# Feed-forward integers stored as bytes, turned in 16-bit pairs and spread to bf16 by VectorE on the way out of PSUM

## The chip, the core and the metric

One NeuronCore of one Trainium2 chip. The metric is the device time of one execution in microseconds (us); less is better. The kernel before takes 1828.61 us, the median of three runs (1828.13 to 1829.11).

## What is computed

A gated cross-attention block and a feed-forward block with quantised weights and activations, each added to the residual. x is 32 x 224 x 512, the context 32 x 750 x 384, the hidden width is 2048.

```python
def act_quant(x):
    scale = 127.0 / jnp.clip(jnp.max(jnp.abs(x), axis=-1, keepdims=True), 1e-05)
    q = jnp.clip(jnp.round(x * scale), -128.0, 127.0) / scale
    ...
def bitlinear(x, w, b):
    xq = act_quant(rmsnorm(x))
    wq = weight_quant(w)
    return jnp.einsum('bsd,fd->bsf', xq, wq) + b
h = bitlinear(x, w1, b1)
h = jax.nn.gelu(h, approximate=False)
return bitlinear(h, w2, b2)
...
x = x + jnp.tanh(g_xattn[0]) * _L0_xattn_ref(_layernorm(x, axis=-1), ctx_768, mask_BxS_bk0, L0_xattn_Wq, L0_xattn_Wkv)
x = x + jnp.tanh(g_ffn[0]) * _L0_ffn_ref(_layernorm(x, axis=-1), L0_ffn_w1, L0_ffn_b1, L0_ffn_w2, L0_ffn_b2)
```

The quantised activations are whole numbers from -127 to 127, the quantised weights are -1, 0 and 1.

## The kernel before

The program has two stages. The first, to about 1372 us, is the attention, batch after batch. The second is the feed-forward: 56 steps (NT) of 128 rows each, s = 0 to 55. Steps 0 and 1 are interleaved with the last batch of the attention (`final`); steps 2 to 7 and 48 to 55 are written out, steps 8 to 47 run in a loop of eight steps per turn (`run_steps`). Each engine has its own instruction stream, in the order of its `step` function, and semaphores tie them together.

What one step does, engine by engine, in the order of each stream:

- **TensorE** (PE): the widening of step s, 16 matmuls of 512 columns in two halves (`widened`, L1686); the turning of the hidden integers of step s-2 (`turned_back`, L1708), 16 transposes of 128 x 128; the turning of the input integers of step s+1 (`inputs`, L1697), 4 transposes; the narrowing of step s-3 (`narrowed`, L1744), 16 matmuls of 512 columns. The widening waits until VectorE has copied the turned inputs.
- **VectorE** (DVE): the first half of the widening out of PSUM, with scale and bias (`widened`, L1250); the four small column operations of step s-1 that give the scale of its integers (`columns`, L1260 to L1266), which wait for a root from GpSimd; the second half of the widening (L1250); the two halves of the turned hidden integers of step s-2 out of PSUM to bf16 (L1302); the turned inputs of step s+1 out of PSUM (`inputs`, L1272); the largest magnitude of step s (`peak`, L1276), which waits for both gelu halves.
- **ScalarE** (ACT): gelu of both halves (L911), the integers of step s-1 (`integers`, L918), the squares of step s and their sum (`squares`, L927), the scaled result of step s-3 out of PSUM (L948).
- **GpSimd** (POOL): mean and root of the sum of squares (L712, L714), and the residual added to the result (L721).
- **SyncE** (SP): loads of xq (the input integers) and x1 (the residual), stores of the result.

Integers before: the hidden integers are float32 words `hq`, made by adding a constant that leaves the integer in the low 16 bits as a float16 near 1536. TensorE transposes these low halves as float16 (`low_halves`, 128 columns at a time), and VectorE subtracts 1536 (`HALF_BIAS`) on the way out of PSUM, float16 to bf16. The input integers `xq` are bf16 in memory and through the transpose.

Into steps 2 to 6, VectorE also does some work of the last two batches of the attention's output (`x1_moments`, L364 and L366; `x1_peak`, L387), and two more `x1_peak` in steps 48 and 49.

Of the kernel before, what the change touches and what calls it, by code (L numbers as in the profile page):

```python
# [5 lines left out]
F32, F32R = mybir.dt.float32, mybir.dt.float32r  # L6
BF16, F16 = mybir.dt.bfloat16, mybir.dt.float16
I32, U8 = mybir.dt.int32, mybir.dt.uint8
ALU = mybir.AluOpType
ACT = mybir.ActivationFunctionType  # L10
# [7 lines left out]
ROUND = 12582912.0  # L18

HALF_BIAS = 1536.0  # L20
ROUND_HALF = ROUND + 0x6600


def gated_cross_attention_bit_ffn(nc, x, ctx_t, mask_row, mask_col, g_xattn, g_ffn,
                                  wq_t, wkv_t, w1_t, b1, w2_t, b2, out):
    B, S, D = x.shape
# [24 lines left out]
    RING = 8  # L51
# [8 lines left out]
    with outer:  # L60
# [9 lines left out]
        x1_d = nc.dram_tensor("x1_rows", [ROWS, D + 1], F32, kind="Internal").ap()  # L70
        xq_d = nc.dram_tensor("xq_rows", [ROWS, D], BF16, kind="Internal").ap()
        x1_s = nc.dram_tensor("x1_slow", [ROWS, D + 1], F32, kind="Internal").ap()
        xq_s = nc.dram_tensor("xq_slow", [ROWS, D], BF16, kind="Internal").ap()
        x_flat = x.rearrange("b s d -> (b s) d")
# [8 lines left out]
        ident = sb("ident", [128, 128])  # L83
        ident_h = sb("ident_h", [128, 128], F16)
        ident_b = sb("ident_b", [128, 128], BF16)
        half = sb("half", [128, 1])
        round_col = sb("round_col", [128, 1])
        minus = sb("minus", [128, 1])
# [8 lines left out]
        f_x, f_c = sb("f_x", [PT, 2, D + 1]), sb("f_c", [PT, 2, D])  # L97
        f_q = sb("f_q", [PT, 2, D], BF16)
        f_stats, f_mv = sb("f_stats", [PT, 2, 6]), sb("f_mv", [PT, 2, 2])
# [15 lines left out]
        x1 = sb("x1", [128, RING, D + 1])  # L115
        xq = sb("xq", [128, 4, D], BF16)
        xq_t = sb("xq_t", [128, 2, DC * 128], BF16)
        hid = sb("hid", [128, 2, F])
        cols = sb("cols", [128, RING, 8])
        hq = sb("hq", [128, 2, F])  # L120
        hq_t = sb("hq_t", [128, 2, FC * 128], BF16)
        yo = sb("yo", [128, 2, D])
        held = lambda n: (4 * n + 31) // 32 * 32
        room = held(DC * D) + 2 * held(CC * 2 * D) + held(CC * M) + 2 * held(2 * CC * M)
        room -= held(F) + held(RING * (D + 1)) + held(2 * D) + held(DC * 128) + held(2 * F) + held(8 * RING)
        room -= held(2 * F) + held(FC * 128) + held(2 * D)
        spare = sb("spare", [128, room // 4])
# [43 lines left out]

        sets.append((two(cut(2 * (D + 1))), two(cut(2 * D)), two(cut(D).bitcast(BF16)), two(cut(12)), two(cut(4)), two(cut(16))))

# [20 lines left out]
        TURN, LAG = 2, 3  # L194
        halves = psum[:].bitcast(F16)
        ps_h = [banks[:, FU * i:FU * i + FU] for i in range(2)]
        ps_h_early = banks[:, 4 * BANK:4 * BANK + FU]
        ps_ht = [halves[:, 4 + g, :] for g in range(2)]
        ps_y = psum[:, 6, :]
        ps_y_end = [psum[:, i, :] for i in range(LAG)]  # L200
        ps_x = psum[:].bitcast(BF16)[:, 7, 0:DC * 128]
        ps_x_early = psum[:].bitcast(BF16)[:, 6, DC * 128:2 * DC * 128]
        EARLY = 2
# [142 lines left out]
        def run_steps(eng, step, first, end):  # L346
            for s in range(first, RING):
                step(s, s, 0)
            with eng.Fori(1, NT // RING - 1) as u:
                for j in range(RING):  # L350
                    step(eng.snap(u * RING + j), j, u)
            for s in range(NT - RING, end):
                step(s, s % RING, s // RING)

        def ring_at(j, u, lag, ring):
# [49 lines left out]
        with nc.Block() as block:  # L405
# [211 lines left out]
            def _(pool):  # L617
# [7 lines left out]
                pool.memset(half[:], -0.5).then_inc(a_const, 1)  # L625
                pool.memset(round_col[:], ROUND_HALF).then_inc(a_const, 1)
                pool.memset(ones[:], 1.0).then_inc(a_const, 1)
                pool.tensor_copy(ident_h[:], ident[:]).then_inc(a_const, 1)
                pool.tensor_copy(ident_b[:], ident[:]).then_inc(a_const, 1)
# [15 lines left out]

                pool.wait_ge(a_const, 7)
                rstd(last, 0)
# [110 lines left out]
            def _(act):  # L758
# [154 lines left out]
                def integers(s, j):  # L913
                    k = s - 1
                    if exists(k):
                        h, c = (j - 1) % 2, cols[:, (j - 1) % RING, :]
                        act.wait_ge(t_hs, k + 1)
                        act.activation(hq[:, h, :], hid[:, h, :], ACT.Identity, scale=c[:, HS:HS + 1],  # L918
                                       bias=round_col[:]).then_inc(t_hq, 1)

                def squares(s, j):
                    act.wait_ge(t_g, 2 * s + 2)
                    if exists(s - 1):
                        act.wait_ge(t_ss, s)
                    if exists(s - 2):
                        act.wait_ge(t_ht, 2 * (s - 2) + 2)
                    act.activation(hq[:, j % 2, 0:F // 2].bitcast(BF16), hid[:, j % 2, :], ACT.Square,  # L927
                                   accum_out=cols[:, j % RING, HSS:HSS + 1]).then_inc(t_ss, 1)
# [74 lines left out]
            def _(dve):  # L1003
# [266 lines left out]
                def inputs(k, j):  # L1270
                    dve.wait_ge(t_xt, k + 1)
                    dve.tensor_copy(xq_t[:, j % 2, :], ps_x_early if is_early(k - 1) else ps_x).then_inc(t_xe, 1)  # L1272

# [13 lines left out]
                def step(s, j, u):  # L1287
                    if exists(s):
                        widened(s, j, u, 0)
                    if is_step(s, EARLY):  # L1290
                        inputs(s + 1, j + 1)
                        widened(s, j, u, 1)
                    columns(s, j)
                    if exists(s) and not is_step(s, EARLY):
                        widened(s, j, u, 1)
                    k = s - TURN
                    if exists(k):
                        for g in range(2):
                            dve.wait_ge(t_ht, 2 * k + g + 1)
                            if exists(k - 2):  # L1300
                                dve.wait_ge(t_y, k - 1)
                            dve.tensor_scalar(hq_t[:, j % 2, FU * g:FU * g + FU], ps_ht[g], HALF_BIAS, 1.0,  # L1302
                                              ALU.subtract, ALU.mult).then_inc(t_hd, 1)
                    if exists(s + 1) and not is_step(s, EARLY):
                        inputs(s + 1, j + 1)
                    if exists(s):
                        peak(s, j)
                    if isinstance(s, int) and s >= NT:
                        finished(NT - LAG + s - NT)
                    for h in range(2):  # L1310
                        if is_step(s, 2 + h):
                            x1_moments(B - 2, h)
                        if is_step(s, 4 + h):
                            x1_peak(B - 2, h)
                        if is_step(s, 5 + h):
                            x1_moments(B - 1, h, main, 1)
                        if is_step(s, NT - RING + h):
                            x1_peak(B - 1, h, main, 1)
# [81 lines left out]
            def _(pe):  # L1400
# [269 lines left out]

                def low_halves(t, n):
                    return t.bitcast(F16).rearrange("p (n e) -> p n e", e=2)[:, 128 * n:128 * n + 128, 0]

                def widened(s, j, i):
# [15 lines left out]
                def inputs(k, j, u):  # L1690
                    slot, n = ring_at(j, u, 0, 4)
                    pe.wait_ge(b_xq[slot], 16 * n)
                    if exists(k - 1):
                        pe.wait_ge(t_xe, k)
                    out_ = ps_x_early if is_early(k - 1) else ps_x
                    for c in range(DC):
                        mm = pe.transpose(out_[:, 128 * c:128 * c + 128], xq[:, slot, 128 * c:128 * c + 128], ident_b[:])  # L1697
                    mm.then_inc(t_xt, 1)

                def turned_back(s, j):  # L1700
                    k = s - TURN
                    if exists(k):
                        pe.wait_ge(t_hq, k + 1)
                        for g in range(2):
                            if exists(k - 1):
                                pe.wait_ge(t_hd, 2 * (k - 1) + g + 1)
                            for c in range(FC // 2):
                                mm = pe.transpose(ps_ht[g][:, 128 * c:128 * c + 128],  # L1708
                                                  low_halves(hq[:, j % 2, :], FC // 2 * g + c), ident_h[:])
                            mm.then_inc(t_ht, 1)  # L1710
# [146 lines left out]
                slow_pe.each(B, slow_first, slow, slow_finish)  # L1857
                pe.wait_ge(a_const, 7)
                for b in range(-1, B - 1):
# [32 lines left out]
```

## Time and profile before

| | |
|---|---|
| median of three runs | 1828.61 us |
| the profiled execution | 1829.27 us |
| its span in the trace | 1827.5 us |
| feed-forward, first step written out for itself (step 2) to the end | about 1374 to 1827.5 us |

The profiled execution lies 0.66 us over the median; its span leaves out 1.8 us that lie around the program. The profile gives for each engine the busy time, and for each instruction its start and length. An instruction of VectorE may start some 0.08 us before the record of the one ahead of it ends, so sums over a stretch are made from start to start.

### The profile page before, as it was taken

How to read it: one execution, taken by the hardware profiler on the slowest of the kernel's cores; microseconds unless marked ns; L12 is line 12 of the kernel's file. 1: busy time of each engine (PE TensorE's matmuls, PEld its weight loads, DVE VectorE, ACT ScalarE, POOL GpSimd, SP SyncE). 2: the span in 40 equal slices, each digit the busy share in tenths (PEclk: the TensorE clock that was granted, in tenths of full speed). 3: DMA queues.
4: the chain of work that ended last, by engine and by line, in shares of the span. 5: the costliest groups of instructions: out<-in, count | busy, mean ns of one | idle time of the engine just before them, and what ended most of it. 6: DMA issues, size and time to landing. Idle time of an engine off the chain costs nothing.

```text
span 1827.5 us, 45446 instructions
## 1 busy us (share of the span) xinstructions
PE 1792.2 (98%) x16947; PEld 1386.1 (76%) x17007; DVE 1159.4 (63%) x2021; ACT 989.3 (54%) x1634; POOL 789.5 (43%) x1088
## 2 busy tenths in 40 slices
PE   6999999999999999999999999999988999999999
PEld 5888888888888888888888888888864455555544
DVE  3555656555555555555555555555569888888887
ACT  3444444444444444444444444444458888888886
POOL 1134444544434344666565555666445222222232
PEclk9999999999999999999999999999999999999999
DMA  4033222223223332222222233322133222222231
GB/s 162 16 99 106 79 81 76 81 78 93 76 81 108 88 100 76 81 76 81 82 90 76 81 107 92 97 76 76 51 108 102 87 74 85 81 77 86 75 114 47
DMA packets 83569, 155.38 MB, mean 85 GB/s; under 512 B 9676, under 2 KB 24012, under 8 KB 83292
## 3 DMA queue, kind: packets, MB, share of 16 engines
q1 hardware_dynamic: 83092, 152.89, 27.6%
q8 instruction: 124, 2.03, 0.5%
q10 hardware_dynamic: 328, 0.25, 0.1%
q14 instruction: 25, 0.20, 0.0%
HBM read 112.64 MB, written 40.46 MB: 84 GB/s over the span
## 4 chain that ended last, share of the span: by engine, by line
PE 89%; ACT 3%; issue 3%; DVE 2%; DMA 1%; POOL 1%; SPq 0%; ACTq 0%; POOLq 0%; DVEq 0%
PE psum L1437 23%; PE psum L1447 22%; PE psum L1467 9%; PE psum L1426 8%; PE psum L1686 7%; PE psum L1744 7%; PE psum L1476 5%; PE psum L1417 3%; PE psum L1708 2%; ACT hq L927 2%; DVE hid L1250 1%; DMA w_q<-in_wq_t 1%; PE psum L1484 1%; ACT hq L918 1%; PE psum L1488 1%
## 5 line engine op out<-in xcount | busy, mean ns | idle before, releaser
L806 ACT ACTIVATE prob<-psum,nmax 114x750 f32<-114x750 f32 x256 | 225.5, 885 | 264.5 <-DVE nmax L1051 264.0
L1056 DVE TENSOR_TENSOR k_l<-psum,k_h 128x376 fp32r<-128x376 f32 (+1 forms) x256 | 139.6, 545 | 306.7 <-ACT k_h L797 306.7
L797 ACT ACTIVATE k_h<-psum 128x376 fp32r<-128x376 f32 (+1 forms) x256 | 124.0, 484 | 307.0 <-PE psum L1437 306.9
L1437 PE MATMUL psum<-y_h,wkv_h 128*128 128x376 f32 (+1 forms) x768 | 278.8, 363 | 2.7 <-ACT xn_t L780 1.4
L1051 DVE TENSOR_REDUCE nmax<-psum 114x1 f32<-114x750 f32 x256 | 228.2, 933 | 77.3 <-PE psum L1426 75.3
L1437 PE MATMUL psum<-y_l,wkv_h 128*128 128x376 f32 (+1 forms) x768 | 255.8, 333 | 0.0
L1437 PE MATMUL psum<-y_h,wkv_l 128*128 128x376 f32 (+1 forms) x768 | 255.7, 333 | 0.0
L360 POOL TENSOR_TENSOR f_x<-f_c,f_x 112x512 f32<-112x512 f32 x62 | 74.2, 1198 | 373.0 <-DMA f_c<-vmean_rows 354.9
L1447 PE MATMUL psum<-wkv_h,y_h 128*125 128x512 f32 x573 | 235.2, 411 | 0.0
L1447 PE MATMUL psum<-wkv_l,y_h 128*125 128x512 f32 x573 | 225.7, 394 | 0.0
L1447 PE MATMUL psum<-wkv_h,y_l 128*125 128x512 f32 x573 | 225.0, 393 | 0.0
L1686 PE MATMUL psum<-w_q,xq_t 128*128 128x512 bf16 x891 | 203.7, 381 | 6.7 <-DVE xq_t L1272 4.5
L1744 PE MATMUL psum<-w_q,hq_t 128*128 128x512 bf16 x842 | 193.8, 379 | 4.4 <-ACT yo L948 1.6
L1467 PEld LDWEIGHTS psum<-ident,prob 114*125 114x125 f32 x1536 | 185.4, 188 | 8.6 <-ACT prob L806 1.4
L1467 PE MATMUL psum<-ident,prob 114*125 114x114 f32 x1536 | 188.2, 272 | 1.8 <-ACT prob L806 1.8
L1686 PEld LDWEIGHTS psum<-w_q,xq_t 128*128 128x128 bf16 x896 | 83.5, 98 | 121.9 <-issue 20.5
L911 ACT ACTIVATE hid<-hid,gelu_in 128x1024 f32<-128x1024 f32 x112 | 127.9, 1144 | 79.7 <-DVE hid L1250 79.7
L1437 PEld LDWEIGHTS psum<-y_h,wkv_h 128*128 128x128 f32 x768 | 144.4, 188 | 33.7 <-issue 17.7
L1065 DVE COPY prob_t<-psum 125x342 f32<-125x342 f32 x256 | 128.1, 511 | 65.6 <-PE psum L1467 57.9
L635 POOL TENSOR_TENSOR y_l<-y,y_h 128x750 fp32r<-128x750 f32 x93 | 151.2, 1656 | 26.4 <-ACT y_h L792 26.4
L1744 PEld LDWEIGHTS psum<-w_q,hq_t 128*128 128x128 bf16 x896 | 85.4, 98 | 94.5 <-ACT yo L948 1.6
L712 POOL TENSOR_SCALAR cols<-cols 128x1 f32<-128x1 f32 x56 | 10.8, 192 | 321.0 <-ACT hq L927 321.0
(147 smaller groups left out, 3339.3 us busy)
## 6 DMA issues: line engine op xcount, KB each, us to landing
y<-in_ctx_t SPq DMA_DIRECT2D x32, 1125.0 KB, 5.9
w_part<-in_w_t SPq DMA_DIRECT2D x32, 512.0 KB, 7.5
x<-x_rows SPq DMA_DIRECT2D x56, 256.5 KB, 2.7
out_rows<-yo SPq DMA_DIRECT2D x56, 256.0 KB, 2.0
x_rows<-f_x SPq DMA_DIRECT2D x62, 224.4 KB, 2.9
f_x<-in_x SPq DMA_DIRECT2D x62, 224.0 KB, 5.4
xq<-xq_rows SPq DMA_DIRECT2D x56, 128.0 KB, 2.2
f_c<-vmean_rows SPq DMA_DIRECT2D x31, 224.0 KB, 6.7
```

The costliest lines, as they stand in the source:

```text
L635: pool.tensor_tensor(y_l[:, slot, c, :], y[:, c, :], y_h[:, slot, c, :].bitcast(F32), ALU.subtract).then_inc(f.yl, 1)
L806: act.activation(prob[:, e, :], ps_score[e][0:RP], ACT.Exp, bias=nmax[:, i:i + 1], accum_out=den[:, i:i + 1]).then_inc(p.exp, 1)
L911: act.activation(seg, seg, ACT.Gelu, scale=gelu_in[:, 0:1]).then_inc(t_g, 1)
L1051: dve.tensor_reduce(nmax[:, i:i + 1], ps_score[e][0:RP], AX.X, ALU.max, negate=True).then_inc(p.max, 1)
L1056: dve.tensor_tensor(k_l[:, g, s0:s1], ps_proj[k_bank[par][g, hf]][:, 0:s1 - s0], k_h[:, g, s0:s1].bitcast(F32), ALU.subtract).then_inc(f.k ...
L1065: dve.tensor_copy(prob_t[:, g % 2, e, MH:MJ, :].rearrange("p j n -> p (j n)"), ps_pt[e][1]).then_inc(p.pd, 1)
L1426: mm = pe.matmul(ps_score[e][0:RP, s0:s1], qs[r, slot, g, :, :].rearrange("p e r -> p (e r)"), ks[r, g, s0:s1], start=(n == 0), stop=(n == 2))
L1437: mm = pe.matmul(out_, ws[:, c, w], ys[:, slot, c, s0:s1], start=(c == 0 and n == 0), stop=(c == CC - 1 and n == 2))
L1447: mm = pe.matmul(out_, ys[:, slot, c, mcols], ws[:, c, D:], start=(c == 0 and n == 0), stop=(c == CC - 1 and n == 2))
L1467: mm = pe.transpose(ps_pt[e][hf][:, RP * j:RP * j + RP], prob[:, e, MC * jj:MC * jj + MC], ident[0:RP, 0:RP])
L1686: mm = pe.matmul(out_[:, BANK * o:BANK * o + BANK], xq_t[:, j % 2, 128 * c:128 * c + 128], w1_q[:, c, at_:at_ + BANK], start=(c == 0), sto ...
L1744: mm = pe.matmul(ps_y_end[k - (NT - LAG)] if is_end(k) else ps_y, hq_t[:, (j - LAG) % 2, 128 * c:128 * c + 128], w2_q[:, c, :], start=(c = ...
```

## The change

The integers are bytes (int8), in memory too. Two neighbouring bytes are taken as one 16-bit word, and TensorE transposes words: 8 transposes instead of 16 for the hidden integers, 2 instead of 4 for the inputs. In PSUM each partition then holds pairs: the bytes of two integers whose rows must be told apart. VectorE copies the bytes out with a step of two bytes, first the even, then the odd ones of each chunk, and widens them to bf16. The rows of the weights are laid out on the host so that they fit this order (`by_pairs`). ScalarE writes the integers straight as int8 (`Copy` with a scale, in place of `Identity` with scale and constant). The squares get a tile of their own (`squared`); the wait that kept them off the integers still to be turned goes to the integers. In VectorE's stream the column operations stand behind both halves of the widening instead of between them. The lines below are the core; what is left out is declarations and the host's layout.

```diff
-        hq = sb("hq", [128, 2, F])
+        hq = sb("hq", [128, 2, F], I8)
+        squared = sb("squared", [128, F], BF16)
...
-        ps_ht = [halves[:, 4 + g, :] for g in range(2)]
+        ps_ht = [pairs[:, 4 + g, 0:FU // 2] for g in range(2)]
+        ps_hb = [bytes_[:, 4 + g, 0:FU] for g in range(2)]
...
+        def by_chunk(t):
+            return t.rearrange("p (c r e) -> p c e r", r=128, e=2)
+
+        def chunks(t):
+            return t.rearrange("p (c e r) -> p c e r", r=128, e=2)
...
                         act.wait_ge(t_hs, k + 1)
-                        act.activation(hq[:, h, :], hid[:, h, :], ACT.Identity, scale=c[:, HS:HS + 1],
-                                       bias=round_col[:]).then_inc(t_hq, 1)
+                        if exists(k - 2):
+                            act.wait_ge(t_ht, 2 * (k - 2) + 2)
+                        act.activation(hq[:, h, :], hid[:, h, :], ACT.Copy, scale=c[:, HS:HS + 1]).then_inc(t_hq, 1)
...
-                    if exists(s - 2):
-                        act.wait_ge(t_ht, 2 * (s - 2) + 2)
-                    act.activation(hq[:, j % 2, 0:F // 2].bitcast(BF16), hid[:, j % 2, :], ACT.Square,
+                    act.activation(squared[:], hid[:, j % 2, :], ACT.Square,
...
-                    dve.tensor_copy(xq_t[:, j % 2, :], ps_x_early if is_early(k - 1) else ps_x).then_inc(t_xe, 1)
+                    dve.tensor_copy(chunks(xq_t[:, j % 2, :]), by_chunk(ps_xb_early if is_early(k - 1) else ps_xb)).then_inc(t_xe, 1)
...
-                    columns(s, j)
                     if exists(s) and not is_step(s, EARLY):
                         widened(s, j, u, 1)
+                    columns(s, j)
...
-                            dve.tensor_scalar(hq_t[:, j % 2, FU * g:FU * g + FU], ps_ht[g], HALF_BIAS, 1.0,
-                                              ALU.subtract, ALU.mult).then_inc(t_hd, 1)
+                            dve.tensor_copy(chunks(hq_t[:, j % 2, FU * g:FU * g + FU]), by_chunk(ps_hb[g])).then_inc(t_hd, 1)
...
-                    for c in range(DC):
-                        mm = pe.transpose(out_[:, 128 * c:128 * c + 128], xq[:, slot, 128 * c:128 * c + 128], ident_b[:])
+                    for c in range(DC // 2):
+                        mm = pe.transpose(out_[:, 128 * c:128 * c + 128], xq[:, slot, 256 * c:256 * c + 256].bitcast(BF16), ident_b[:])
...
-                            for c in range(FC // 2):
-                                mm = pe.transpose(ps_ht[g][:, 128 * c:128 * c + 128],
-                                                  low_halves(hq[:, j % 2, :], FC // 2 * g + c), ident_h[:])
+                            for c in range(FC // 4):
+                                at_ = FU * g + 256 * c
+                                mm = pe.transpose(ps_ht[g][:, 128 * c:128 * c + 128], hq[:, j % 2, at_:at_ + 256].bitcast(BF16), ident_b[:])
```

## Rows read from the trace of the kernel before

**Rows 1.** The page's first part: busy time, share of the span, instructions, by engine.

```profile
PE 1792.2 (98%) x16947; PEld 1386.1 (76%) x17007; DVE 1159.4 (63%) x2021; ACT 989.3 (54%) x1634; POOL 789.5 (43%) x1088
```

**Rows 2.** Busy table of one stretch of the feed-forward loop: engines, clock, DMA, GB/s.

```profile
core 0: us, PE busy (x) PEld busy (x) DVE busy (x) ACT busy (x) POOL busy (x), PEclk, DMA share, GB/s
...
1500.00:1600.00 100.00, 99.29 (x623) 50.80 (x633) 84.52 (x123) 81.79 (x74) 22.69 (x36) 1.00 0.27 83
```

**Rows 3.** Timeline of all engines, one loop step: start, length, engine, line, operation [idle before].

```profile
1602.34 0.19 POOL L712 TENSOR_SCALAR cols<-cols 128x1 f32<-128x1 f32 x1 [6.26 <-ACT hq L927]
...
1603.20 0.21 DVE L1260 TENSOR_SCALAR cols<-cols 128x1 f32<-128x1 f32 x1 [1.20 <-POOL cols L714]
...
1605.26 1.15 ACT L911 ACTIVATE hid<-hid,gelu_in 128x1024 f32<-128x1024 f32 x1 [1.50 <-DVE hid L1250]
...
1606.32 2.08 ACT L918 ACTIVATE hq<-hid,round_col,cols 128x2048 f32<-128x2048 f32 x1
1606.34 0.41 DVE L1272 COPY xq_t<-psum 128x512 bf16<-128x512 bf16 x1
...
1606.88 3.62 PE L1686 MATMUL psum<-w_q,xq_t 128*128 128x512 bf16 x16
1608.30 1.89 ACT L927 ACTIVATE hq<-hid 128x2048 bf16<-128x2048 f32 x1
1608.87 1.27 DVE L1250 SCALAR_TENSOR_TENSOR hid<-psum,x,b_row 128x1024 f32<-128x1024 f32 x1
...
1610.35 1.06 PE L1708 MATMUL psum<-ident_h,hq 128*128 128x128 f16 x16
1610.48 0.19 POOL L712 TENSOR_SCALAR cols<-cols 128x1 f32<-128x1 f32 x1 [6.26 <-ACT hq L927]
...
1611.24 0.39 PE L1697 MATMUL psum<-ident_b,xq 128*128 128x128 bf16 x4
```

**Rows 4.** Timeline of VectorE alone, from the peak of step 5 to that of step 6.

```profile
1402.60 2.27 DVE L1276 TENSOR_REDUCE cols<-hid 128x1 f32<-128x2048 f32 x1
1404.80 0.68 DVE L364 BATCH_NORM_STATS2 v<-v 112x6 f32<-112x512 f32 x1
...
1406.22 1.27 DVE L1250 SCALAR_TENSOR_TENSOR hid<-psum,x,b_row 128x1024 f32<-128x1024 f32 x1
...
1408.09 1.27 DVE L1250 SCALAR_TENSOR_TENSOR hid<-psum,x,b_row 128x1024 f32<-128x1024 f32 x1
1409.28 1.28 DVE L1302 TENSOR_SCALAR hq_t<-psum 128x1024 bf16<-128x1024 f16 x2
1410.48 0.41 DVE L1272 COPY xq_t<-psum 128x512 bf16<-128x512 bf16 x1
1410.81 2.27 DVE L1276 TENSOR_REDUCE cols<-hid 128x1 f32<-128x2048 f32 x1
```

**Rows 5.** VectorE's groups over the span: shapes, count | busy us, mean ns | idle.

```profile
L1065 DVE COPY prob_t<-psum 125x342 f32<-125x342 f32 x256 | 128.1, 511 | 65.6 <-PE psum L1467 57.9
...
L1302 DVE TENSOR_SCALAR hq_t<-psum 128x1024 bf16<-128x1024 f16 x112 | 71.6, 680 | 1.2 <-PE psum L1708 1.2
...
L1061 DVE COPY v<-psum 125x512 f32<-125x512 f32 x96 | 66.4, 691 | 79.3 <-PE psum L1447 76.1
...
L1272 DVE COPY xq_t<-psum 128x512 bf16<-128x512 bf16 x56 | 23.1, 412 | 0.0
```

**Rows 6.** Timeline: a widening that VectorE did wait for.

```profile
1787.28 3.62 PE L1686 MATMUL psum<-w_q,xq_t 128*128 128x512 bf16 x16
...
1789.31 1.28 DVE L1250 SCALAR_TENSOR_TENSOR hid<-psum,x,b_row 128x1024 f32<-128x1024 f32 x1 [0.88 <-PE psum L1686]
```

**Rows 7.** Timeline of VectorE: the peaks of steps 2 and 7.

```profile
1378.70 2.28 DVE L1276 TENSOR_REDUCE cols<-hid 128x1 f32<-128x2048 f32 x1
...
1418.90 2.27 DVE L1276 TENSOR_REDUCE cols<-hid 128x1 f32<-128x2048 f32 x1
```

**Rows 8.** Timeline of the tail: peak of step 54, last half of the widening.

```profile
1802.31 2.27 DVE L1276 TENSOR_REDUCE cols<-hid 128x1 f32<-128x2048 f32 x1
...
1807.67 1.27 DVE L1250 SCALAR_TENSOR_TENSOR hid<-psum,x,b_row 128x1024 f32<-128x1024 f32 x1
```

More of the change, by code:

```diff
@@ L6 @@
 F32, F32R = mybir.dt.float32, mybir.dt.float32r
-BF16, F16 = mybir.dt.bfloat16, mybir.dt.float16
+BF16 = mybir.dt.bfloat16
 I32, U8 = mybir.dt.int32, mybir.dt.uint8
+I8 = mybir.dt.int8
 ALU = mybir.AluOpType
@@ L18 @@
 ROUND = 12582912.0
-HALF_BIAS = 1536.0
-ROUND_HALF = ROUND + 0x6600
 def gated_cross_attention_bit_ffn(nc, x, ctx_t, mask_row, mask_col, g_xattn, g_ffn,
@@ L70, in gated_cross_attention_bit_ffn @@
         x1_d = nc.dram_tensor("x1_rows", [ROWS, D + 1], F32, kind="Internal").ap()
-        xq_d = nc.dram_tensor("xq_rows", [ROWS, D], BF16, kind="Internal").ap()
+        xq_d = nc.dram_tensor("xq_rows", [ROWS, D], I8, kind="Internal").ap()
         x1_s = nc.dram_tensor("x1_slow", [ROWS, D + 1], F32, kind="Internal").ap()
-        xq_s = nc.dram_tensor("xq_slow", [ROWS, D], BF16, kind="Internal").ap()
+        xq_s = nc.dram_tensor("xq_slow", [ROWS, D], I8, kind="Internal").ap()
         x_flat = x.rearrange("b s d -> (b s) d")
@@ L83, in gated_cross_attention_bit_ffn @@
         ident = sb("ident", [128, 128])
-        ident_h = sb("ident_h", [128, 128], F16)
         ident_b = sb("ident_b", [128, 128], BF16)
         half = sb("half", [128, 1])
-        round_col = sb("round_col", [128, 1])
         minus = sb("minus", [128, 1])
@@ L97, in gated_cross_attention_bit_ffn @@
         f_x, f_c = sb("f_x", [PT, 2, D + 1]), sb("f_c", [PT, 2, D])
-        f_q = sb("f_q", [PT, 2, D], BF16)
+        f_q = sb("f_q", [PT, 2, D], I8)
         f_stats, f_mv = sb("f_stats", [PT, 2, 6]), sb("f_mv", [PT, 2, 2])
@@ L115, in gated_cross_attention_bit_ffn @@
         x1 = sb("x1", [128, RING, D + 1])
-        xq = sb("xq", [128, 4, D], BF16)
+        xq = sb("xq", [128, 4, D], I8)
         xq_t = sb("xq_t", [128, 2, DC * 128], BF16)
@@ L124, in gated_cross_attention_bit_ffn @@
         room = held(DC * D) + 2 * held(CC * 2 * D) + held(CC * M) + 2 * held(2 * CC * M)
-        room -= held(F) + held(RING * (D + 1)) + held(2 * D) + held(DC * 128) + held(2 * F) + held(8 * RING)
-        room -= held(2 * F) + held(FC * 128) + held(2 * D)
+        room -= held(F) + held(RING * (D + 1)) + held(D) + held(DC * 128) + held(2 * F) + held(8 * RING)
+        room -= 2 * held(F // 2) + held(FC * 128) + held(2 * D)
         spare = sb("spare", [128, room // 4])
@@ L170, in two @@
             return piece.rearrange("p (h n) -> p h n", h=2)
-        sets.append((two(cut(2 * (D + 1))), two(cut(2 * D)), two(cut(D).bitcast(BF16)), two(cut(12)), two(cut(4)), two(cut(16))))
+        sets.append((two(cut(2 * (D + 1))), two(cut(2 * D)), two(cut(D // 2).bitcast(I8)), two(cut(12)), two(cut(4)), two(cut(16))))
         stage = w_q[:].bitcast(F32)
@@ L194, in gated_cross_attention_bit_ffn @@
         TURN, LAG = 2, 3
-        halves = psum[:].bitcast(F16)
+        pairs = psum[:].bitcast(BF16)
+        bytes_ = psum[:].bitcast(I8)
         ps_h = [banks[:, FU * i:FU * i + FU] for i in range(2)]
         ps_h_early = banks[:, 4 * BANK:4 * BANK + FU]
-        ps_ht = [halves[:, 4 + g, :] for g in range(2)]
+        ps_ht = [pairs[:, 4 + g, 0:FU // 2] for g in range(2)]
+        ps_hb = [bytes_[:, 4 + g, 0:FU] for g in range(2)]
         ps_y = psum[:, 6, :]
         ps_y_end = [psum[:, i, :] for i in range(LAG)]
-        ps_x = psum[:].bitcast(BF16)[:, 7, 0:DC * 128]
-        ps_x_early = psum[:].bitcast(BF16)[:, 6, DC * 128:2 * DC * 128]
+        ps_x, ps_xb = pairs[:, 7, 0:D // 2], bytes_[:, 7, 0:D]
+        ps_x_early, ps_xb_early = pairs[:, 6, D:D + D // 2], bytes_[:, 6, 2 * D:3 * D]
         EARLY = 2
@@ L625, in _ @@
                 pool.memset(half[:], -0.5).then_inc(a_const, 1)
-                pool.memset(round_col[:], ROUND_HALF).then_inc(a_const, 1)
                 pool.memset(ones[:], 1.0).then_inc(a_const, 1)
-                pool.tensor_copy(ident_h[:], ident[:]).then_inc(a_const, 1)
                 pool.tensor_copy(ident_b[:], ident[:]).then_inc(a_const, 1)
@@ L644, in rstd @@
                     pool.sem_clear(own_var)
-                pool.wait_ge(a_const, 7)
+                pool.wait_ge(a_const, 5)
                 rstd(last, 0)
@@ L1669, in period @@
                         odd(b, t, has_part(b), projects_ahead(b))
-                def low_halves(t, n):
-                    return t.bitcast(F16).rearrange("p (n e) -> p n e", e=2)[:, 128 * n:128 * n + 128, 0]
                 def widened(s, j, i):
@@ L1857, in _ @@
                 slow_pe.each(B, slow_first, slow, slow_finish)
-                pe.wait_ge(a_const, 7)
+                pe.wait_ge(a_const, 5)
                 for b in range(-1, B - 1):
@@ L1872, with by_pairs @@
     from concourse.bass_utils import run_bass_kernel_spmd
+    def by_pairs(t):
+        return np.asarray(t).reshape(-1, 128, 2, t.shape[1]).transpose(0, 2, 1, 3).reshape(t.shape)
     mask = np.asarray(mask_BxS_bk0)
@@ L1880 @@
         g_xattn=g_xattn, g_ffn=g_ffn, wq_t=np.transpose(L0_xattn_Wq), wkv_t=np.transpose(L0_xattn_Wkv),
-        w1_t=np.transpose(L0_ffn_w1), b1=L0_ffn_b1, w2_t=np.transpose(L0_ffn_w2), b2=L0_ffn_b2)
+        w1_t=by_pairs(np.transpose(L0_ffn_w1)), b1=L0_ffn_b1, w2_t=by_pairs(np.transpose(L0_ffn_w2)), b2=L0_ffn_b2)
     nc = bacc.Bacc("TRN2", target_bir_lowering=False, num_devices=1)
```

## The prediction

> **What bounds the kernel now.** I read the busy shares first. Over the whole span TensorE is busy 98%, and VectorE, the next, 63% [rows 1]. That average hides two stages, so the second view is the busy table of a stretch of the feed-forward loop: TensorE 99.3%, VectorE 84.5%, ScalarE 81.8%, granted clock 1.00 [rows 2]. A busy TensorE is not proof that it is the limit, so the third view is the timeline of one step [rows 3], and the reader should walk round it. GpSimd's mean starts at 1602.34 and again at 1610.48: a step takes 8.14 us. TensorE's own work in it: the widening from 1606.88 to 1610.35 is 3.47 us for 16 matmuls of 512 columns, the narrowing has 16 of the same size, and the 16 transposes run from 1610.35 to 1611.24, 0.89 us or 56 ns each; the four input transposes cost 0.22 by that price. Sum 3.47 + 3.47 + 0.89 + 0.22 = 8.05 us of 8.14.
>
> There is a second ring of nearly the same length, and it runs through four engines: columns on VectorE (idle 1.20 us for GpSimd's root), second half of the widening, gelu on ScalarE (idle 1.50 us for VectorE), integers from 1606.32, squares from 1608.30, mean and root on GpSimd, columns again [rows 3]. So two limits lie together at 8.05 and 8.14 us, and VectorE, with 1.2 us idle in each step, is the engine that waits. The change shortens both rings and pays on VectorE; the question is what VectorE has to spare.
>
> VectorE's work without idle is read where it never waits: from the peak of step 5 to the peak of step 6 it runs through, 1402.60 to 1410.81 or 8.21 us, of which 1404.80 to 1406.22, 1.42 us, is work of the attention (one pair of moments, one peak) that other steps don't have. What is left is **6.79 us** [rows 4]. Against 8.14 it has 1.35 us to give in each step.
>
> **The change, part by part.**
>
> *Half the transposes.* 8 instead of 16 and 2 instead of 4, at 56 ns: 0.56 us a step off TensorE, which then needs 7.49 us. The change also gives TensorE nothing new to wait for.
>
> *Columns behind both halves.* This opens the ring through ScalarE: the second half no longer waits for GpSimd's root. Counted from the start of a step's first half: the second half ends at 2.4 us, gelu at 3.6, the integers (1.98, from 1606.32 to 1608.30) at 5.6, the squares (1.89 plus reading the sum) at 7.7, mean and root some 0.8 later at 8.5. The columns that want the root come up in the next step at about 2.4 + 8.2 = 10.6. They have 2 us to spare, so the idle 1.20 goes [rows 3]. The four small operations cost the same in either place. Behind them now wait the copies of the hidden integers and, through these, only a narrowing one step later.
>
> *The hidden integers as bytes.* Two copies of 1024 elements per step, today float16 to bf16, 680 ns each [rows 5]. No row shows VectorE reading bytes, or reading with a step, out of PSUM. The nearest rows are the copies of float32 out of PSUM: 511 ns for 342 elements, 691 for 512, so 1.06 ns for each element more and 691 + 512 x 1.06 = 1.23 us for 1024 [rows 5]. The 16-bit copies go at (680 - 412) / 512 = 0.52 ns an element, twice as fast, and they are the only ones out of PSUM with 16 bits on both sides. The low end of the price is therefore no change (680 ns), the high end at full rate for one element at a time is the widening itself, 1.19 us from start to start for 1024 [rows 4] against 0.60 today (two in 1.20), +0.59. I take the float32 price, +0.55 each, since bytes are the one operand here that isn't 16 bits wide on the reading side; +0.53 is its low end. The cheap end is a rival below.
>
> The Trainium skill, "VectorE: DVE Perf Modes", section "What auto-detection actually checks", says that out of PSUM two elements a cycle need every tensor to be 16-bit with unit step. That speaks against this change, and the float rows agree with it (half the rate of the 16-bit ones); no run here shows it for bytes. By that page's cycle table, 120 cycles and one for each element out of PSUM, a copy of 1024 would be an estimated 1.19 us, and the sum below 2 us smaller.
>
> *The input integers as bytes.* One copy of 512: 412 ns today, 691 as float32 [rows 5]: +0.28, ends 0 and 0.30.
>
> *ScalarE.* Integers without a constant, into bytes, and squares into their own tile: same element counts, 2.08 and 1.89 us [rows 3]; price between -0.1 and +0.1 each, taken as nothing, covered by 18% idle on ScalarE [rows 2]. The wait moved to the integers asks for transposes of two steps earlier, long done; gelu and squares stand behind it and lose nothing. GpSimd writes bytes instead of bf16 in the attention stage and is 43% busy [rows 1]; the loads of xq are halved; taken as nothing, -0.5 to +0.5 us in all.
>
> *The sum for a loop step.* VectorE: 6.79 + 2 x 0.55 + 0.28 = **8.17 us**, without idle; ends 6.79 + 2 x 0.53 + 0.27 = 8.12 and 6.79 + 2 x 0.59 + 0.30 = 8.27. TensorE 7.49. So VectorE takes over as the limit at almost exactly today's 8.14, and what TensorE is spared becomes its idle time. One thing decides hundredths: the inputs' copy ends at 1606.75, the widening starts 0.13 later and VectorE's next first half 1.99 after that, just when the peak is through [rows 3]; where VectorE did have to wait it was 2.03 [rows 6]. So 0 to 0.05 us a step may be added; I leave it in the range.
>
> *Where the idle was already used.* Steps in which VectorE has the attention's work to do have no 1.35 us to give, so there the whole price shows. From the peak of step 2 to that of step 7 the trace has 40.20 us [rows 7]; in these five steps lie four pairs of moments and two peaks of the attention, 2 x 1.42 + 2 x 0.87 = 4.6 us by [rows 4]. After: 5 x 8.17 + 4.6 = 45.4, so **+5.2 us**. Step 2 itself, where VectorE also runs in a row: +1.4. Three input copies in the last attention batch, on which TensorE waits: 0 to 0.28 each, +0.5. Two peaks in steps 48 and 49, 0.6 each, now uncovered: +1.2. The 47 other steps: 47 x 0.03 = +1.4.
>
> *The tail.* The last half of the widening starts 5.36 us after the peak of step 54 [rows 8]; without the columns ahead of it 2.20 + 1.19 = 3.39 by [rows 4], 2 us earlier, and the last gelu and squares with it. The two last copies, each pair 1.1 us longer, stand between the last integers and the last narrowing. I take -0.9, ends -2 and 0.
>
> Together 5.2 + 1.4 + 0.5 + 1.2 + 1.4 - 0.9 = **+8.8 us**. On the profiled execution, 1829.27, that is 1838.1; that execution lies 0.66 over the median, so the median should come to **1837.4 us**. With the ends of the byte price and the wait of 0.05 the case runs from 1834 (53 steps at 8.12) to 1846.
>
> **The rivals.**
>
> *Bytes move as fast as 16-bit words (faster).* If a copy of bytes stays at 680 ns, VectorE stays at 6.79 us, and TensorE sets the step at 7.5. 47 steps x 0.64 = 30 us, and 1.6 in the five early steps (33.95 + 4.6 against 40.2): about 1797; with 0.1 us a step of semaphore time, 1801. It decides as soon as the copy is under about 1.0 us (two of 1.0 and an input copy of 0.55 make 7.6). For it: both sides are narrower than float32. Against it: every float32 copy goes at half the rate. Chance 0.14.
>
> *The same, lost in the noise.* As forecast, but with the low price, no added wait and a tail that gives back 2 us: 1828 to 1832. A measurement of this kernel can tell about 0.2%, 3.7 us, from no change. Chance 0.14.
>
> *VectorE, without idle, collects other waits.* With nothing to spare, each late semaphore shows: the first half behind TensorE, the turn of the loop. At 0.2 us a step more it is 54 x 0.2 = 11 us, 1848. For it: the 0.04 between 1.99 and 2.03 us is all the room there is. Chance 0.12.
>
> *Reading with a step of two bytes costs double.* Then a copy takes some 2.2 us from start to start and a step 10.9: +2.7 x 54, about 1980. No row shows a step out of PSUM. Chance 0.04. That the columns still wait for the root, so that the order does nothing, I give 0.02, because of the 2 us counted above.
>
> **How the numbers follow.** Forecast 0.54 beyond the bound of 0.2%, the same 0.14, other waits 0.12, doubled reads 0.04, idle kept 0.02, fast bytes 0.14. Slower by over 0.2%: 0.54 + 0.12 + 0.04 + 0.02 = 0.72. Within: 0.14. Faster: 0.14. The range 1828 to 1850 holds the forecast, the same and the other waits, 0.80, and leaves out fast bytes on the one side and doubled reads on the other.
>
> **What would show it.** Right: VectorE's busy share in the loop rises from 84% to 97% or more, TensorE's falls to about 92%, the byte copies read 1.2 us and the input copies 0.69, the columns wait for nothing, a step is 8.1 to 8.25 us, and the five early steps take some 45 us. Wrong: copies under 1.0 us, with TensorE still at 99% and a step of 7.5 us (the fast rival); or copies of 1.2 us with VectorE idle in front of its first half, named as waiting for TensorE (other waits).

## The result: 36 us slower, where 9 were forecast

| kernel | median us | ratio to the kernel before, 95% interval | mean step in the loop, us |
|---|---|---|---|
| before | 1828.5 | | 8.15 |
| changed | 1864.9 (1864.4 to 1866.4) | 1.0200 (1.0183 to 1.0218) | 8.71 |

The mean step is the distance between GpSimd's means of two successive steps, over some 30 steps between 1440 and 1700 us; it takes in the turns of the loop, where two of eight steps of the changed kernel are longer by 0.1 us. The profiled execution of the changed kernel spans 1864.6 us, 37.1 more than that of the kernel before. The direction was right, the size was not: the time lies outside the range of 1828 to 1850.

The first view is the busy table of the changed kernel, same stretch and columns as [rows 2].

```profile
1500.00:1600.00 100.00, 87.38 (x480) 41.88 (x489) 93.94 (x116) 75.28 (x69) 22.67 (x36) 1.00 0.22 68
```

TensorE fell from 99.3% to 87.4%: it is no longer the limit. But VectorE stands at 93.9% and not at the 97% or more that the forecast wanted: it has taken over, and it still idles 6% of a step. What for, the list of waits in the loop says (who waits for whom: us in total, times, longest):

```profile
ACT hid L914 <- DVE hid L1252: 71.9, 70, 1.6
...
PE psum L1684 <- DVE xq_t L1274: 37.4, 34, 1.3
DVE hid L1252 <- PE psum L1684: 14.5, 35, 0.4
```

Two engines wait for each other. TensorE waits for VectorE's copy of the turned inputs, and VectorE waits for TensorE's widening. In the kernel before, VectorE waited for GpSimd at the columns [rows 3]; that wait is gone. The timeline of one step, VectorE and TensorE (columns as in [rows 3]):

```profile
1603.11 2.28 DVE L1278 TENSOR_REDUCE cols<-hid 128x1 f32<-128x2048 f32 x1
...
1603.55 3.40 PE L1684 MATMUL psum<-w_q,xq_t 128*128 128x512 bf16 x15 [1.26 <-DVE xq_t L1274]
...
1605.30 1.28 DVE L1252 SCALAR_TENSOR_TENSOR hid<-psum,x,b_row 128x1024 f32<-128x1024 f32 x1
...
1606.79 0.61 PE L1707 MATMUL psum<-ident_b,hq 128*128 128x128 bf16 x8
1606.99 1.28 DVE L1252 SCALAR_TENSOR_TENSOR hid<-psum,x,b_row 128x1024 f32<-128x1024 f32 x1 [0.41 <-PE psum L1684]
...
1608.19 0.20 DVE L1262 TENSOR_SCALAR cols<-cols 128x1 f32<-128x1 f32 x1
...
1608.91 2.36 DVE L1304 CAST hq_t<-psum 128x1024 bf16<-128x1024 int8 x2
1611.19 0.68 DVE L1274 CAST xq_t<-psum 128x512 bf16<-128x512 int8 x1
...
1611.79 2.28 DVE L1278 TENSOR_REDUCE cols<-hid 128x1 f32<-128x2048 f32 x1
```

From peak to peak it is 8.68 us. The two halves of the widening start 1.69 us apart; without a wait they start 1.19 apart (the 1.27 us record less its overlap, as in [rows 4]). So **0.50 us** is lost in front of the second half. The rest, 8.18, is VectorE's work, and the forecast had 8.17 for it.

Last, the prices, from the groups of VectorE in the loop (shapes, count | busy us, mean ns | idle):

```profile
L1304 DVE CAST hq_t<-psum 128x1024 bf16<-128x1024 int8 x73 | 86.0, 1220 | 0.5
...
L1274 DVE CAST xq_t<-psum 128x512 bf16<-128x512 int8 x37 | 25.2, 681 | 0.0
```

1.22 and 0.68 us, where [rows 5] had given 1.23 and 0.69. The copies cost what they were said to cost.

### The profile page after: what moved, and what is told of

The parts are those of the page before. It is cut to its first block, busy times and chain, and to the rows that moved or that the text cites. A ratio compares the mean times of both kernels' runs of the same rounds, so it can differ in the third digit from the quotient of the medians.

```text
span 1864.6 us, 44335 instructions
## 1 busy us (share of the span) xinstructions
PE 1770.2 (95%) x16396; PEld 1357.7 (73%) x16447; DVE 1234.4 (66%) x2021; ACT 989.2 (53%) x1634; POOL 789.5 (42%) x1086
## 4 chain that ended last, share of the span: by engine, by line
PE 81%; DVE 10%; issue 7%; ACT 1%; DMA 1%; DVEq 0%; ACTq 0%; SPq 0%; POOL 0%; POOLq 0%
PE psum L1438 23%; PE psum L1448 21%; PE psum L1684 9%; PE psum L1468 9%; PE psum L1427 8%; PE psum L1477 5%; DVE hq_t L1304 4%; PE psum L1418 3%; DVE xq_t L1274 2%; DVE hid L1252 1%; DVE cols L1278 1%; PE psum L1485 1%; DMA w_q<-in_wq_t 1%; DVE cols L1262 1%; PE psum L1489 1%
## 5 line engine op out<-in xcount | busy, mean ns | idle before, releaser
L1742 PE MATMUL psum<-w_q,hq_t 128*128 128x512 bf16 x871 | 200.3, 381 | 2.1 <-DVE hq_t L1304 0.6
L1252 DVE SCALAR_TENSOR_TENSOR hid<-psum,x,b_row 128x1024 f32<-128x1024 f32 x112 | 142.7, 1279 | 20.2 <-PE psum L1684 20.2
```

The source lines that it names most:

```text
L1252: dve.scalar_tensor_tensor(out=hid[:, j % 2, at_], in0=ps_h_early if is_early(s) else ps_h[i], scalar=x1[:, slot, D:D + 1], in1=b1_row[:, ...
L1742: mm = pe.matmul(ps_y_end[k - (NT - LAG)] if is_end(k) else ps_y, hq_t[:, (j - LAG) % 2, 128 * c:128 * c + 128], w2_q[:, c, :], start=(c = ...
```

## The theories

**A, lost cover.** TensorE makes the second half 8 matmuls after the first, half of the 3.47 us for 16, 1.73 us, by [rows 3]. VectorE needs 1.19 us for the first half. Before, the four column operations (0.68 us) and their wait stood between, and 1.19 + 0.68 = 1.87 covered 1.73. With the columns gone VectorE arrives half a microsecond early, and since the byte copies have used up its room, that half microsecond is added to the step.

**B, the bytes.** VectorE's and TensorE's work with bytes takes 8.68 us in whatever order; the wait is only where the surplus shows.

**C, the ring.** The ring through ScalarE and GpSimd is what matters, and the order of the columns counts for that alone.

## The experiments

**The columns back between the halves.** All else as in the changed kernel.

```diff
+                    columns(s, j)
                     if exists(s) and not is_step(s, EARLY):
                         widened(s, j, u, 1)
-                    columns(s, j)
```

> The changed kernel with one part undone: the columns stand again between the two halves of the widening. Theory A (lost cover): in the changed kernel VectorE comes to the second half 1.19 us after the first, TensorE delivers it 1.69 us after, and 0.50 us is lost in each of some 46 steps; four column operations of 0.68 us in between cover that. VectorE's work alone is then the step: 8.19 us instead of 8.68. Expected 1838 to 1843 us, second half with no wait for TensorE. Theory B (the bytes themselves: VectorE's and TensorE's work with bytes takes 8.68 us in whatever order): 1862 to 1867. Theory C (the columns between the halves close the ring through ScalarE and GpSimd again, and it costs more than the cover gives): above 1850, with the columns waiting for GpSimd.

Measured: **1837.6 us**, 0.4 below the range of theory A, ratio 1.0048 (1.0031 to 1.0065), 8.18 us a step. Its timeline of VectorE:

```profile
1602.28 1.27 DVE L1252 SCALAR_TENSOR_TENSOR hid<-psum,x,b_row 128x1024 f32<-128x1024 f32 x1
1603.47 0.20 DVE L1262 TENSOR_SCALAR cols<-cols 128x1 f32<-128x1 f32 x1
...
1604.20 1.28 DVE L1252 SCALAR_TENSOR_TENSOR hid<-psum,x,b_row 128x1024 f32<-128x1024 f32 x1
1605.40 2.35 DVE L1304 CAST hq_t<-psum 128x1024 bf16<-128x1024 int8 x2
```

VectorE waits nowhere in these rows. This is the byte change without the move, and 27 of the 36 us are gone with one moved line. B falls. C falls too in this kernel: no wait for GpSimd's root shows, so the ring is shorter than 8.18 us and costs nothing.

**The move alone, on the kernel before.** Integers stay float16.

```diff
-                    columns(s, j)
                     if exists(s) and not is_step(s, EARLY):
                         widened(s, j, u, 1)
+                    columns(s, j)
```

> The kernel before with only the columns moved behind both halves; integers stay float16. Theory A: the second half is held for TensorE by up to 0.50 us here too, but VectorE has 1.35 us to spare in a step, so nothing is lost; the ring through GpSimd is opened and TensorE's 8.05 us sets the step: 1821 to 1829 us. Rival (the hold adds to every step, whatever room there is): 1850 or more. Rival (the ring was no limit): 1828 to 1830.

Measured: **1821.1 us**, ratio 0.9957 (0.9940 to 0.9974), 8.03 us a step: faster than the kernel before. Its busy table, two halves in its timeline, and the wait in its list:

```profile
1500.00:1600.00 100.00, 100.00 (x643) 52.67 (x642) 86.81 (x124) 84.66 (x76) 23.11 (x38) 1.00 0.26 81
```

```profile
1607.33 1.28 DVE L1250 SCALAR_TENSOR_TENSOR hid<-psum,x,b_row 128x1024 f32<-128x1024 f32 x1 [0.55 <-PE psum L1686]
...
1609.05 1.28 DVE L1250 SCALAR_TENSOR_TENSOR hid<-psum,x,b_row 128x1024 f32<-128x1024 f32 x1 [0.44 <-PE psum L1686]
```

```profile
DVE hid L1250 <- PE psum L1686: 36.9, 76, 0.6
```

The same wait is there, twice in a step, and costs nothing: VectorE, busy 86.8%, has room for it, and TensorE is at work without a gap (100.0% of the stretch from 1500 to 1600). So the move opens the ring and is worth 7.5 us as long as VectorE is not the limit. It is the same line that costs 27 us when VectorE is.

**Inputs copied first.** The columns stay behind both halves; VectorE copies the turned inputs ahead of the hidden integers, so TensorE starts the next widening some 2.3 us earlier in VectorE's row.

```diff
                     columns(s, j)
+                    if exists(s + 1) and not is_step(s, EARLY):
+                        inputs(s + 1, j + 1)
                     k = s - TURN
...
-                    if exists(s + 1) and not is_step(s, EARLY):
-                        inputs(s + 1, j + 1)
```

> The changed kernel with only the order of VectorE's copies changed: the input integers are copied ahead of the two copies of the hidden integers, so that TensorE starts the next widening some 2.3 us earlier against VectorE. Columns stay behind both halves. Theory A: the second half is ready long before VectorE comes to it, no hold, a step of 8.19 us: 1838 to 1843 us. Theory B (bytes cost 8.68 us in whatever order): 1862 to 1867.

Measured: **1840.0 us**, ratio 1.0059 (1.0043 to 1.0076), 8.18 us a step. Its VectorE runs the two halves as one merged piece, with no wait named:

```profile
1607.25 2.28 DVE L1278 TENSOR_REDUCE cols<-hid 128x1 f32<-128x2048 f32 x1
1609.44 2.46 DVE L1252 SCALAR_TENSOR_TENSOR hid<-psum,x,b_row 128x1024 f32<-128x1024 f32 x2
```

The cover is lost here as in the changed kernel, but there is nothing left to cover. Two different edits that remove the same wait give the same step.

**A later second half.** The other direction: TensorE's transposes are put between the halves of the widening, which adds no work and delays the second half by 0.45 us.

```diff
                         widened(s, j, 0)
+                        if s_in_loop(s):
+                            turned_back(s, j)
                         widened(s, j, 1)
-                    turned_back(s, j)
+                    if not (exists(s) and s_in_loop(s)):
+                        turned_back(s, j)
```

> The changed kernel with TensorE's 8 transposes of the hidden integers moved between the two halves of the widening (steps 3 to 55), which delays the second half by 8 x 56 ns = 0.45 us and changes no amount of work. Theory A (VectorE pays for each 0.1 us by which the second half comes late): the hold grows from 0.50 to 0.95 us, a step to 9.1 us: 1883 to 1892 us. Theory B (byte work alone sets 8.68 us): 1863 to 1867.

Measured: **1884.4 us**, ratio 1.0301 (1.0284 to 1.0318), 9.15 us a step.

```profile
1603.50 1.27 DVE L1255 SCALAR_TENSOR_TENSOR hid<-psum,x,b_row 128x1024 f32<-128x1024 f32 x1
1605.64 1.28 DVE L1255 SCALAR_TENSOR_TENSOR hid<-psum,x,b_row 128x1024 f32<-128x1024 f32 x1 [0.86 <-PE psum L1687]
```

The halves start 2.14 us apart instead of 1.69: 0.45 us, and the step grew by 0.44. VectorE pays in full for each part of a microsecond by which the second half is late.

**Bytes for the hidden integers alone.** Inputs stay bf16, with four transposes and a 16-bit copy (the core of the diff; the declarations and the host's layout of the first weight follow it).

```diff
-                    dve.tensor_copy(chunks(xq_t[:, j % 2, :]), by_chunk(ps_xb_early if is_early(k - 1) else ps_xb)).then_inc(t_xe, 1)
+                    dve.tensor_copy(xq_t[:, j % 2, :], ps_x_early if is_early(k - 1) else ps_x).then_inc(t_xe, 1)
...
-                    for c in range(DC // 2):
-                        mm = pe.transpose(out_[:, 128 * c:128 * c + 128], xq[:, slot, 256 * c:256 * c + 256].bitcast(BF16), ident_b[:])
+                    for c in range(DC):
+                        mm = pe.transpose(out_[:, 128 * c:128 * c + 128], xq[:, slot, 128 * c:128 * c + 128], ident_b[:])
```

> The changed kernel with bytes for the hidden integers alone: the input integers stay bf16, four transposes and a 16-bit copy, as in the kernel before. Columns behind both halves. Theory A: VectorE's row is shorter by 0.27 us (a copy of 0.41 instead of 0.68) and the hold in front of the second half stays at 0.50: a step of 8.41 us, 1848 to 1853 us. Rival (the hold hangs on the input bytes): 8.0 to 8.15 us a step, 1825 to 1832.

Measured: **1849.4 us**, ratio 1.0111 (1.0094 to 1.0127), 8.44 us a step: 0.27 less than the changed kernel, which is the input copy's price, with the wait of 0.41 still named in front of the second half. TensorE's two extra transposes cost nothing.

```profile
1605.32 1.28 DVE L1252 SCALAR_TENSOR_TENSOR hid<-psum,x,b_row 128x1024 f32<-128x1024 f32 x1 [0.41 <-PE psum L1684]
```

**16-bit words out of PSUM.** The two hidden copies read 1024 contiguous 16-bit words instead of bytes with a step; the rest, the late second half included, is as in the changed kernel. This kernel leaves out the separating of the bytes, so it says something of the time alone.

```diff
-                            dve.tensor_copy(chunks(hq_t[:, j % 2, FU * g:FU * g + FU]), by_chunk(ps_hb[g])).then_inc(t_hd, 1)
+                            dve.tensor_copy(hq_t[:, j % 2, FU * g:FU * g + FU], psum[:].bitcast(mybir.dt.int16)[:, 4 + g, 0:FU]).then_inc(t_hd, 1)
```

> The changed kernel, but VectorE copies the hidden integers out of PSUM as 1024 contiguous 16-bit words each, not as bytes with a step: the hidden integers are then not the right ones, all else is as in the changed kernel, hold included. If a 16-bit copy costs 0.68 us and not 1.22, theory A gives VectorE 8.19 - 1.08 + 0.50 = 7.6 us against TensorE's 7.5, and the hold costs little: 1800 to 1812 us. That would say that the lost cover costs only because the byte copies had used up VectorE's room. If the copy of 16-bit integers also goes one at a time (1.22 us): 1862 to 1867. If the hold costs 0.5 us whatever the room: over 1820.

Measured: **1805.1 us**, ratio 0.9871 (0.9855 to 0.9888), 7.64 us a step. The copy's group and the second half:

```profile
L1304 DVE CAST hq_t<-psum 128x1024 bf16<-128x1024 int16 x79 | 50.9, 686 | 0.5
```

```profile
1606.22 1.27 DVE L1252 SCALAR_TENSOR_TENSOR hid<-psum,x,b_row 128x1024 f32<-128x1024 f32 x1
1607.92 1.28 DVE L1252 SCALAR_TENSOR_TENSOR hid<-psum,x,b_row 128x1024 f32<-128x1024 f32 x1 [0.43 <-PE psum L1684]
```

686 ns against 1220: this is the forecast's fast rival, had it been true (it gave 1801). The wait of 0.43 us is still there, and the step is VectorE's 8.18 - 2 x 0.54 + 0.50 = 7.60, close to TensorE's 7.5. The change as a whole would be 24 us faster than the kernel before (1829.2 beside this run), then, if the hidden copies cost no more than they did. That is not the halved transposes' worth alone: the moved columns are in it, and the dearer input copies. The copy differs from the changed kernel's in two things, words for bytes and no step; which of the two makes it cheap, this run doesn't tell.

**Input copies on ScalarE.** From step 4 on, behind the second gelu; columns stay behind both halves.

```diff
+                def inputs(k, j):
+                    act.wait_ge(t_xt, k + 1)
+                    act.activation(chunks(xq_t[:, j % 2, :]), by_chunk(ps_xb), ACT.Copy).then_inc(t_xe, 1)
...
                         gelu(s, j, 1)
+                    if exists(s + 1) and not is_step(s, EARLY):
+                        inputs(s + 1, j + 1)
...
-                    if exists(s + 1) and not is_step(s, EARLY):
-                        inputs(s + 1, j + 1)
```

> The changed kernel with the copies of the input integers (from step 4 on) on ScalarE, behind the second gelu, and not on VectorE. VectorE's work falls to 8.19 - 0.60 = 7.59 us, TensorE's is 7.49, ScalarE's about 7.0. Theory A: the next widening no longer hangs on VectorE's row, the hold goes, and a step takes 7.6 to 7.7 us: 1800 to 1812 us, faster than the kernel before. Theory B (VectorE loses 0.5 us a step to bytes in whatever order): 8.1 us a step, 1830 to 1836. Rival (the copy now comes too late on ScalarE, and TensorE waits for it): over 7.9 us a step, 1820 or more, with TensorE named as waiting for ScalarE.

Measured: **1808.2 us**, ratio 0.9886 (0.9869 to 0.9902), 7.60 us a step: 20 us faster than the kernel before, 57 faster than the changed one. Busy table and the copy in its new place:

```profile
1500.00:1600.00 100.00, 99.85 (x553) 48.30 (x552) 98.92 (x120) 94.02 (x94) 24.46 (x39) 1.00 0.25 79
```

```profile
1606.82 0.58 ACT L918 ACTIVATE xq_t<-psum 128x512 bf16<-128x512 int8 x1
```

TensorE 99.9%, VectorE 98.9%, ScalarE 94.0%: three engines are nearly full at once. The widening now starts when ScalarE is done and not when VectorE is, VectorE's list of waits is empty in the loop, and VectorE's row is 0.60 us shorter.

**The same with the columns between the halves.** The last kernel, and the order of the columns as in the first experiment.

> Input copies on ScalarE as in the run that did so, but the columns between the two halves again. Theory (the ring): columns, second half, gelu, input copy, integers, squares, mean and root, columns is 8.05 us without the copy and about 8.55 with it, and it sets the step, though no engine has that much work: 1845 to 1855 us, with VectorE's columns waiting for GpSimd. Rival (the order doesn't matter once VectorE is relieved): 1806 to 1812.

Measured: **1851.0 us**, ratio 1.0118 (1.0101 to 1.0135), 8.53 us a step. No engine has that much work (VectorE is busy 88.9%, TensorE 90.6%); the list of waits names the ring:

```profile
DVE cols L1268 <- POOL cols L717: 29.9, 35, 0.9
PE psum L1688 <- ACT xq_t L918: 23.5, 36, 0.8
```

So theory C was not idle talk. Here the ring columns, second half, gelu, input copy, integers, squares, root, columns is the longest thing, 8.53 us against a reckoned 8.55, and the move of the columns is worth 43 us. One line is worth +27 us, -7.5 us or -43 us, depending on which ring is the longest at the time.

The wait of the changed kernel closes a ring too, through two engines, and the rows allow it to be added up (the sums were made after the runs). From one copy of the turned inputs (1602.51) it goes through the whole widening to the second half (1606.99), the columns, the two hidden copies, and the next copy of the inputs (1611.19): 8.68 us. The peak and the first half are not in it, since they run while TensorE is widening. VectorE's own work is 8.18 us, and the longer of the two sets the step. From peak to peak, away from the turns of the loop, the reckoning gives each run: transposes between the halves 8.68 + 0.45 = 9.13 (measured 9.12), hidden bytes alone 8.68 - 0.27 = 8.41 (8.41), 16-bit copies 8.68 - 1.08 = 7.60 (7.61). With the columns between the halves the ring is 8.68 - 0.72 = 7.96 us, with the inputs first 8.68 - 2.28 = 6.40, and VectorE's 8.18 sets the step (8.18 in both). With the move alone it is 8.68 - 1.08 - 0.27 = 7.33, less than TensorE's 8.05 (8.02), which fits the wait being free there.

## Where the prediction was right and where it failed

By the peaks of VectorE, the 37.1 us of the span lie as follows (the first peak of each stretch in the kernel before is in [rows 7] and [rows 8]; in the changed kernel they start at 1382.00, 1428.84 and 1837.70):

| stretch | measured | forecast |
|---|---|---|
| to the peak of step 2 | +3.3 | +1.9 |
| peak of step 2 to step 7 | +6.6 | +5.2 |
| peak of step 7 to step 54 | +25.5 | +2.6 |
| from there to the end | +1.7 | -0.9 |

*Right:* the price of the byte copies (1.22 and 0.68 us), with no charge for the step of two bytes beyond the rate of float32 words (bytes without a step were not measured), VectorE's work per step (8.18 against 8.17), TensorE's fall below the limit, the end of the wait at the columns, ScalarE with room to spare (integers 1.99 us instead of 2.08). The step that the sum described was measured too: it is that of the first experiment, 8.18 us, and of the run with the inputs first. The first experiment's 1837.6 us, where the sum said 1837.4, is closer than its parts, and that is luck: in the order of the table, its profiled execution has +2.8, +6.7, +1.6 and -0.2 us, and it lies 2.5 us over the median.

*The step that failed* is "Columns behind both halves". It took from the move only what it opens, the ring, and charged nothing for what it leaves uncovered: "the second half ends at 2.4 us", which is twice 1.19 without a wait, and "the four small operations cost the same in either place". They do within 0.04 us, but in the old place they covered TensorE's second half. The trace of before had all that was needed: 16 matmuls in 3.47 us, so 1.73 us between the halves, against 1.19 us from one half to the next instruction [rows 3, 4]. I checked the meeting with TensorE at the first half alone, found hundredths there ("0 to 0.05 us a step"), and gave other waits 0.2 us and a chance of 0.12. The wait was 0.50 us. It also let "what TensorE is spared" become idle time without asking where in the step that falls: it falls ahead of the widening, which waits some 1.1 us in each step for the copied inputs (37.4 us in 34 waits), and so the widening can't run ahead of VectorE. In the stretch from step 7 to 54 the trace names VectorE's wait 45 times:

```profile
DVE hid L1252 <- PE psum L1684: 18.3, 45, 0.4
```

With the overlap of some 0.08 us that each wait also destroys and the list leaves out, these 18.3 us are about 22 of the 22.9 that this stretch has over the forecast. The first experiment, without the wait, takes 385.1 us (1428.38 to 1813.43) for the same stretch where the changed kernel takes 408.9. The move's sign was right for the kernel before (the second experiment), and wrong for the kernel that the bytes make of it.

*Right once more:* the attention's extra work in steps 48 and 49 was charged in full, 0.6 us each on top of 8.17. From peak to peak these steps take 8.77 us (1785.74 to 1794.51). Their neighbours, without that work, take 8.60: the extra work stands between peak and first half, and so TensorE has both halves ready when VectorE comes, and the two run on without a wait. It covers, as the columns did.

```profile
1785.74 2.28 DVE L1278 TENSOR_REDUCE cols<-hid 128x1 f32<-128x2048 f32 x1
1787.94 0.68 DVE L392 TENSOR_REDUCE v<-v 112x1 f32<-112x512 f32 x1
1788.53 2.47 DVE L1252 SCALAR_TENSOR_TENSOR hid<-psum,x,b_row 128x1024 f32<-128x1024 f32 x2
...
1794.51 2.28 DVE L1278 TENSOR_REDUCE cols<-hid 128x1 f32<-128x2048 f32 x1
```

*An error of the sum:* a copy of 1.19 us instead of 1.23 was said to make it 2 us smaller; 54 steps of two copies make 54 x 2 x 0.04 = 4.3 us.

*The two ends:* TensorE's granted clock fell at two places that cost time. The widening of step 4, after 3.95 us without a matmul, takes 5.31 us instead of 3.6 [rows 3]; the last narrowings, after two waits of 1.19 and 0.66 us, take 8.20 us. First the matmuls, then the busy tables of the two stretches, columns as in [rows 2]; the clock column reads 0.72 and 0.83 of the higher level, 2.4 GHz, a mixture with the lower, 1.2 GHz:

```profile
1391.19 5.31 PE L1684 MATMUL psum<-w_q,xq_t 128*128 128x512 bf16 x16 [3.95 <-DVE xq_t L1274]
```

```profile
1853.01 8.20 PE L1742 MATMUL psum<-w_q,hq_t 128*128 128x512 bf16 x31 [0.22 <-issue]
```

```profile
1391.00:1397.00 6.00, 5.80 (x26) 2.66 (x28) 4.85 (x6) 3.17 (x4) 3.98 (x8) 0.72 0.16 54
...
1853.00:1861.00 8.00, 7.99 (x31) 3.28 (x30) 3.76 (x4) 0.00 (x0) 0.00 (x0) 0.83 0.26 98
```

At step 4 VectorE is held for 0.51 and 0.61 us in front of the two halves, 1.1 of the 1.4 us by which the early steps missed. The run with the inputs first bears this out: there the widening of step 4 comes after 1.71 us without a matmul, runs at a granted clock of 1.00, and the five early steps take 45.4 us, the forecast's number.

```profile
1388.74 3.63 PE L1684 MATMUL psum<-w_q,xq_t 128*128 128x512 bf16 x16 [1.71 <-DVE xq_t L1274]
```

In the kernel before, the last narrowings are one row of 6.85 us at a clock of 1.00, so their slowness is 1.4 of the 2.6 us by which the tail missed. It can't be put down to the two waits ahead of them: the first experiment has the same two waits, and its last narrowings run at a clock of 1.00.

```profile
1827.46 0.40 PE L1707 MATMUL psum<-ident_b,hq 128*128 128x128 bf16 x4 [0.66 <-DVE hq_t L1304]
1827.69 7.32 PE L1742 MATMUL psum<-w_q,hq_t 128*128 128x512 bf16 x32
```

The other 1.2 us of the tail were not followed up. What made the clock fall stays open. The idle time just ahead doesn't settle it: after the same 3.53 us without a matmul, the widening of step 3 takes 3.63 us in the first experiment and 5.31 in the run with the input copies on ScalarE.

Before the peak of step 2 the changed kernel is 1.4 us over the forecast. Step 2 itself came as said (8.12 us from peak to peak instead of 6.79, +1.3 where +1.4 was forecast). The rest lies ahead of the peak of step 1, which starts at 1373.88 instead of 1371.91; in the other runs with bytes it starts anywhere between 1371.2 and 1375.4, and with the move alone at 1374.1, so no cause in the change is shown for it.

## What to carry to other kernels

An instruction that you move away may have been covering the time that another engine needs: before you book the gain of opening one ring, list for each instruction that then follows directly when its input is ready and how long its new predecessor takes. Two pieces of one result that are produced 1.73 us apart can't be consumed 1.19 us apart; something must stand between them, or the producer must start earlier. And a wait is only worth as much as the waiting engine lacks room: the same 0.5 us was free with VectorE at 87%, and cost 27 us when VectorE was the limit. When two engines wait for each other, add up the ring that their waits close: the step is the longest of that ring and of each engine's own work. So weigh a move in the kernel that the other edits make, not in the one before.

## What the runs showed of the hardware

VectorE reads bytes with a step of two out of PSUM at the rate of float32 words: 1220 ns for 1024 into bf16 and 681 for 512, where 512 float32 words take 691 [rows 5]; 1024 contiguous 16-bit words take 686. Whether it is the byte or the step that holds the copy at the lower rate, no run tells. ScalarE does the same copy of 512 bytes in 0.58 us. Transposes of pairs of bytes as 16-bit words cost no more than those of float16 numbers: 8 in 0.44 us (1606.79 to 1607.23 in the changed kernel, where the next transposes start), 55 ns each.
